# Cross-attention on 8 cores: queue orders of five engines changed, one small load moved to SyncE

### What does this kernel compute?

```python
qn  = layer_norm(x,   g_q,  be_q)          # x   (16, 224, 512)
kvn = layer_norm(ctx, g_kv, be_kv)         # ctx (16, 750, 384)
q, k, v = qn @ Wq.T + bq, kvn @ Wk.T + bk, kvn @ Wv.T + bv
attn = softmax(q @ k.T)                    # no scale, over 750 keys
out  = x + (attn @ v) @ Wd.T + bd          # (16, 224, 512) f32
```

### What does the change do?

Five queues are reordered; no arithmetic is added or removed. SyncE issues `vec_rows` first, in place of ScalarE. TensorE does all of `fold_w2` in one go with the turning of batch 1's peaks before its last quarter, `context(0, 0)` then starts in another PSUM bank (the first batch's p instead of batch 1's bias is what it waits for), and `spread_bias(1)`, `sum_p(0)` and `spread_rinv(0)` go into the middle of context groups. VectorE does batch 0's `lo_p` and `add_p` ahead of most of batch 1's `max_p`, both `join_p` late, and `invert(0)` ahead of two of the three `lo_w2`. GpSimd takes two `lo_rt` ahead of `rstd_z(0)` and one `lo_wvd` ahead of `rstd_z(1)`.

```diff
-C_PLACES = [[(7, 0), (7, N), (2, 0)], [(4, 0), (4, N), (5, 0)]]
+C_PLACES = [[(2, 0), (2, N), (7, 0)], [(4, 0), (4, N), (5, 0)]]
-RINV_PLACES = [(2, N), (6, 0)]
+RINV_PLACES = [(7, N), (6, 0)]
...
 # SyncE
+            sp.dma_start(vec_rows[:], vecs_in).then_inc(vec_rows_loaded, 16)
             load_wkq(0)
...
 # TensorE
-            def context(b, k):
+            def context(b, k, js=range(MT)):
                 if b == 0 and k == 0:
-                    pe.wait_ge(bias_row_ready, PB)
-                elif b == 0 and k == KC - 1:
                     pe.wait_ge(p_added[0], PF - 1)
+                elif b == 0 and k == KC - 1:
+                    pe.wait_ge(bias_row_ready, PB)
...
-            for e in range(EC):
-                fold_w2(0, e)
-            turn_top(1)
-            for k in range(1, KC):
+            for k in range(KC):
                 for e in range(EC):
                     fold_w2(k, e)
-                    if k == 1 and e == 1:
-                        spread_bias(1)
-            for k in range(KC):
-                context(0, k)
+                    if k == KC - 1 and e == 2:
+                        turn_top(1)
+            context(0, 0, range(PF))
+            spread_bias(1)
+            context(0, 0, range(PF, MT))
+            context(0, 1)
+            context(0, 2)
+            context(1, 0, range(PF))
             sum_p(0)
-            context(1, 0)
+            context(1, 0, range(PF, MT))
+            context(1, 1, range(PF))
             spread_rinv(0)
-            context(1, 1)
+            context(1, 1, range(PF, MT))
             sum_p(1)
...
 # ScalarE
-            act.dma_start(vec_rows[:], vecs_in).then_inc(vec_rows_loaded, 16)
...
-            take_bias(1)
             normalise_z(1, 4)
             normalise_z(1, 5)
-            exp_p(1, 0)
-            hi_p(1, 0)
-            copy_p(1)
             hi_z(1, 2)
-            for f in range(1, PF):
+            hi_w2(0)
+            take_bias(1)
+            for f in range(PF):
                 exp_p(1, f)
                 hi_p(1, f)
-            for k in range(KC):
-                hi_w2(k)
+                if f == 0:
+                    copy_p(1)
+            hi_w2(1)
+            hi_w2(2)
...
 # VectorE
-            for j in range(PF):
-                max_p(1, j)
             lo_p(0, 0)
-            for j in range(PF, MT):
+            max_p(1, 0)
+            lo_p(0, 1)
+            add_p(0, 1)
+            lo_p(0, 2)
+            add_p(0, 2)
+            for j in range(1, MT):
                 max_p(1, j)
             bias_p(1)
-            lo_p(0, 1)
-            add_p(0, 1)
+            lo_w2(0)
             for j in range(MT):
                 shift_p(1, j)
-            lo_p(0, 2)
-            add_p(0, 2)
-            join_p(0)
             lo_p(1, 0)
             lo_p(1, 1)
+            join_p(0)
+            lo_p(1, 2)
             add_p(1, 1)
-            lo_p(1, 2)
             add_p(1, 2)
             join_p(1)
+            invert(0)
+            lo_w2(1)
+            lo_w2(2)
...
 # GpSimd
+            lo_rt(1, 0)
+            lo_rt(1, 1)
             rstd_z(0)
-            for k in range(KC):
-                lo_rt(1, k)
+            lo_rt(1, 2)
+            lo_wvd(0)
             rstd_z(1)
-            for e in range(EC):
+            for e in range(1, EC):
                 lo_wvd(e)
```

More of the change, by code:

```diff
@@ L431, in spread_rinv @@
                 last.then_inc(rinv_filled, 1)
-            def context(b, k):
+            def context(b, k, js=range(MT)):
                 cols = slice(k * P, (k + 1) * P)
                 if b == 0 and k == 0:
+                    pe.wait_ge(p_added[0], PF - 1)
+                elif b == 0 and k == KC - 1:
                     pe.wait_ge(bias_row_ready, PB)
-                elif b == 0 and k == KC - 1:
-                    pe.wait_ge(p_added[0], PF - 1)
                 elif b == 1 and k == 0:
@@ L442, in context @@
                     pe.wait_ge(p_added[1], 1)
-                for j in range(MT):
+                for j in js:
                     if k == 0:
@@ L451, in context @@
                     last = nc.tensor.matmul(into, z_lo[b][0:MK, j, cols], pt_hi[b][:, j, :], start=False, stop=j == MT - 1)
-                last.then_inc(c_filled, 1)
+                if js[-1] == MT - 1:
+                    last.then_inc(c_filled, 1)
             def hidden(b, f):
@@ L885, in _ @@
                 shift_p(0, j)
-            for j in range(PF):
-                max_p(1, j)
             lo_p(0, 0)
-            for j in range(PF, MT):
+            max_p(1, 0)
[4 more added lines that the diff above has]
+            for j in range(1, MT):
                 max_p(1, j)
             bias_p(1)
-            lo_p(0, 1)
-            add_p(0, 1)
+            lo_w2(0)
             for j in range(MT):
                 shift_p(1, j)
-            lo_p(0, 2)
-            add_p(0, 2)
-            join_p(0)
             lo_p(1, 0)
             lo_p(1, 1)
+            join_p(0)
+            lo_p(1, 2)
             add_p(1, 1)
-            lo_p(1, 2)
             add_p(1, 2)
             join_p(1)
+            invert(0)
+            lo_w2(1)
+            lo_w2(2)
             for k in range(KC):
-                lo_w2(k)
-            invert(0)
+                scale_c(0, k)
             dot_c2(0)
+            for k in range(KC):
+                lo_c(0, k)
+            invert(1)
             dot_c2(1)
-            for b in range(PB):
-                for k in range(KC):
[L912 to L917, removed]
+            dot_c2(2)
+            for k in range(KC):
+                scale_c(1, k)
             dot_c2(3)
+            for k in range(KC):
+                lo_c(1, k)
             dve.wait_ge(x_cols_loaded, 16)
```

### Where does the old version spend its time?

How to read it: one execution, slowest core, us unless ns; L and a number is a source line. 1 busy time by engine, 2 the same in 40 slices (tenths; PEclk the granted TensorE clock), 3 DMA queues, 4 the chain that set the end, 5 groups by cost and what they waited for, 6 DMA issues and landing times.

```text
span 80.9 us, 1341 instructions; the slowest of 8 cores (78.7 to 80.9 us)
## 1 busy us (share of the span) xinstructions
PE 70.7 (87%) x455; PEld 60.2 (74%) x455; DVE 59.0 (73%) x158; ACT 42.3 (52%) x73; POOL 44.7 (55%) x57
## 2 busy tenths in 40 slices
PE   2755999999999999999999747999999599999920
PEld 2553555657779997999999316889999599999920
DVE  0006785962689998897498887899999998499420
ACT  3303307354999225899947999999800052430000
POOL 4013568659587079999999999999920000000000
PEclk9999999999999999999999999999999999999999
DMA  0699999999999349999983000000000000002434
GB/s 4 191 245 287 267 260 324 321 377 301 309 343 327 132 83 324 239 303 292 282 345 152 5 0 0 0 0 0 0 0 8 0 0 0 0 0 83 149 104 130
DMA packets 4191, 12.51 MB, mean 155 GB/s; under 512 B 477, under 2 KB 1527, under 8 KB 3799
## 3 DMA queue, kind: packets, MB, share of 16 engines
q1 hardware_dynamic: 4144, 12.40, 50.3%
q10 hardware_dynamic: 39, 0.01, 0.1%
HBM read 11.49 MB, written 0.92 MB: 153 GB/s over the span
## 4 chain that ended last, share of the span: by engine, by line
PE 47%; DVE 18%; ACT 17%; issue 9%; DMA 5%; DVEq 0%
PE ps L315 14%; PE ps L291 8%; PE ps L293 8%; PE ps L292 8%; DMA vec_rows<-in_vecs 5%; DVE z_stats L741 3%; DVE ps L776 3%; ACT z L550 3%; ACT xt_hi L532 3%; DVE pt_lo L655 3%; DVE p_sum L789 2%; ACT pt_hi L571 2%; ACT z_hi L555 2%; PE ps L449 2%; ACT ps L567 2%
## 5 line engine op out<-in xcount | busy, mean ns | idle before, releaser
L315 PE MATMUL ps<-wkc,wkq 128*128 128x385 f32 x32 | 13.1, 573 | 1.0 <-ACT wkc L522 1.0
L977 POOL TENSOR_TENSOR rt_lo<-raw_t,rt_hi 128x750 fp32r<-128x750 f32 x6 | 10.9, 1841 | 2.1 <-ACT rt_hi L540 2.1
L315 PEld LDWEIGHTS ps<-wkc,wkq 128*128 128x128 f32 x32 | 7.1, 228 | 6.3 <-issue 3.5
L982 POOL TENSOR_TENSOR z_lo<-z,z_hi 125x384 fp32r<-125x384 f32 x12 | 11.7, 1012 | 0.0
L449 PE MATMUL ps<-pt_hi,z_hi 125*128 125x224 f32 x36 | 10.1, 281 | 0.0
L291 PE MATMUL ps<-g_hi,rt_hi 128*125 128x224 f32 x36 | 10.0, 279 | 0.1
L450 PE MATMUL ps<-pt_lo,z_hi 125*128 125x224 f32 x36 | 9.9, 275 | 0.0
L451 PE MATMUL ps<-pt_hi,z_lo 125*128 125x224 f32 x36 | 9.9, 274 | 0.0
L292 PE MATMUL ps<-g_lo,rt_hi 128*125 128x224 f32 x36 | 9.8, 272 | 0.0
L293 PE MATMUL ps<-g_hi,rt_lo 128*125 128x224 f32 x36 | 9.8, 271 | 0.0
L988 POOL TENSOR_TENSOR wvd_lo<-wvd,wvd_hi 128x512 fp32r<-128x512 f32 (+1 forms) x8 | 8.9, 1158 | 0.0
(11 more groups left out here) (112 smaller groups left out, 187.4 us busy)
## 6 DMA issues: line engine op xcount, KB each, us to landing
z<-in_ctx SPq DMA_DIRECT2D x2, 1152.0 KB, 17.6
raw_t<-in_ctx_cols SPq DMA_DIRECT2D x6, 375.0 KB, 14.1
wkq<-in_wkq SPq DMA_DIRECT2D x4, 448.0 KB, 8.2
wvd<-in_wvd SPq DMA_DIRECT2D x4, 448.0 KB, 7.5
wd_rows<-in_wd_rows SPq DMA_DIRECT2D x1, 1024.0 KB, 13.0
x<-in_x SPq DMA_DIRECT2D x2, 448.0 KB, 9.6
x_cols<-in_x_cols SPq DMA_DIRECT2D x1, 896.0 KB, 12.1
out<-x_cols SPq DMA_DIRECT2D x8, 112.0 KB, 2.7
```

The lines of the kernel that those rows point to most:

```text
L315: last = nc.tensor.matmul(into, wkq[:, e, at:at + P], wkc[:, e, 0:KD + 1], start=start, stop=stop)
L977: nc.gpsimd.tensor_tensor(rt_lo[b][:, k, :], raw_t[b][:, k, :], rt_hi[b][:, k, :].bitcast(F32), ALU.subtract).then_inc(rt_split, 1)
L982: nc.gpsimd.tensor_tensor(z_lo[b][0:MK, j, :], z[b][0:MK, j, :], z_hi[b][0:MK, j, :].bitcast(F32), ALU.subtract).then_inc(z_split[b], 1)
```

### How fast was the old version?

| | |
|---|---|
| time, median of 3 runs | 83.23 us (83.04 to 83.67) |
| the profiled execution | 82.67 us, span of its slowest core (core 1) 80.9 us |
| spans of the 8 cores | 78.7 to 80.9 us |
| busy, share of the span | TensorE 87%, VectorE 73%, GpSimd 55%, ScalarE 52% |
| chain that ended last | TensorE 47%, VectorE 18%, ScalarE 17%, issue 9%, DMA 5% |

### What was predicted before the run?

TensorE was taken to set the end, so the gain is its removed idle time: 83.23 us less 2.0 from the fold on and 0.4 at the start gives 80.8 us, range 79.5 to 82.1.

### Faster or slower?

The kernel now needs 4.0% less time.

The changed kernel took 79.85 us (median of 4 runs, 79.64 to 80.18), the kernel before 83.16 us beside it. The ratio is 0.9595, with a 95% interval of 0.9543 to 0.9647: 3.3 us faster. The profiled execution took 80.18 us; the spans of its cores are 74.7 to 78.4 us, where they were 78.7 to 80.9.

The account below looks back on a forecast made before the run.

Parts of the forecast that it names:

- TensorE's idle time sets the gain: From 43.4 us on, the change is worth what it removes of TensorE's idle time, 1.92 us and 0.81 us in two stretches.
- GpSimd's wvd_lo some 2 us earlier: In GpSimd's queue, two lo_rt fill its 3.00 us wait before z_var, so wvd_lo ends some 2 us earlier.
- The peaks turned later: In TensorE's queue at the fold, batch 1's peaks are turned behind work that doesn't need them; no separate size given.
- join_p(0) in its plain 0.4 us: On VectorE, moved behind lo_p(1, 1), join_p(0) falls after z_lo's end and takes 0.4 us instead of 4.42.
- A gain of 2.0 us behind the start of the fold: From 43.4 us on, 2.73 us of TensorE idle time goes and new waits take back about 0.7.
- new waits at the peaks and at the second reciprocal: On TensorE, batch 1's peaks before the last fold and the second reciprocal behind lo_c take back about 0.7 us.
- A gain of 0.4 us at the start: vec_rows first in SyncE's queue ends TensorE's 1.17 us wait; first weights, issued some 0.4 us later, then limit.
- The faster pace of fold_a's weight loads: At the start, the pace of 0.32 us instead of 0.64 could come up to 1.2 us earlier; left to the range.
- The strongest way to a slower kernel: On VectorE, join_p(0) meets z_lo again ahead of lo_p(1, 2) and invert(0): about 3 us stall, 84.2 us; slower by over 1%: 0.03.

### Why was the prediction right, and where its terms were off?

**The main cause.** The 3.3 us come from TensorE's stops behind the start of fold_w2, and two of them were coupled. In the kernel before, TensorE stood 0.9 us in the fold for batch 1's peaks (the largest score of each softmax row), and VectorE's queue stood 4.42 us in join_p(0), an addition with both operands in SBUF, until GpSimd's row of z_lo had ended; that set when the reciprocal of batch 0's row sums was ready. With the turning of the peaks alone moved later in the kernel before, the time was 0.9949 of it: TensorE's wait for the peaks fell to 0.2 us and its wait for the reciprocal rose from 0.8 to 1.5 us. With the join alone moved it was 0.9974, as TensorE's granted clock fell behind the stop at the peaks in six of eight cores: those needed 34.3 to 34.6 us from the fold on, the two that kept 1.00 only 32.9. With both it was 0.9734 (0.9666 to 0.9801), well beyond the product of the two, 0.992. The other part is GpSimd's order: with it alone put back in the changed kernel, 1.4% of the time returned (ratio 0.9738 against 0.9595), as TensorE again waited 1.0 us for wvd_lo. From the start of the fold to the start of the last output addition the cores took 34.33 us before, 32.29 with turn and join moved, 32.04 with all of the change but GpSimd's order, 30.91 with all of it. So 2.0 us are turn and join, 1.1 GpSimd's order, and 0.25 the rest of the reordering, which no run took apart; the end of VectorE's queue (scale_c, lo_c, invert(1), dot_c2) belongs to it, which the change reorders too though the diff as cut doesn't show it.

**TensorE's idle time sets the gain.** Right in kind. The prediction read 1.92 us at the fold and 0.81 us at the reciprocal from the busy times of two stretches; TensorE is busy throughout both after, but the time fell by 3.3 us, more than their sum of 2.73. It took them as separate terms; that the one fed the other, and that removing either alone gives 0.5% or less, it did not say.

**GpSimd's wvd_lo some 2 us earlier, as two lo_rt fill its wait before z_var.** Right: it ended 1.9 us after the fold's start instead of 4.0.

**The peaks turned later, behind work that doesn't need them.** Right: TensorE's wait for them fell from 0.9 to 0.2 us.

**join_p(0) in its plain 0.4 us once it lies behind z_lo.** Right: 0.38 us. In all eight cores of the kernel before the join had ended 0.23 to 0.26 us after z_lo, which the traces alone show. The Trainium skill, "SBUF — State Buffer", section "Who interferes with whom", says that a VectorE instruction with two SBUF inputs contends with a GpSimd instruction that reads SBUF; the same page's "Summary: rules for kernel authors" says that the second to issue blocks until the first finishes. That the join was blocked while z_lo ran agrees with the trace. How long does not: the join stood 4.42 us, and 8.49 us in one core when it was put early, while one z_lo instruction takes 1.0 us (11.69 us for 12); the measurement decides, it can stand over many of them.

**A gain of 2.0 us behind the start of the fold.** Too small; it measured 3.4. This is the term that was mis-sized, in three ways. First, the prediction took 0.7 us off for new waits at the peaks and at the second reciprocal; 0.2 us of a wait for the peaks is all that the view of TensorE's waits has. Second, it priced a stop at its idle time. TensorE's same 234 matmuls of this stretch counted 31.22 us of busy time before and 30.64 after, at a granted clock of 1.00 in both, as the last matmul ahead of a stop shows its full 0.40 us though in a row the next one starts after 0.23. These two make the 3.1 us by which the cores that had kept their clock became faster (34.0 to 30.9). Third, it read the slowest core alone, in which the clock had stayed at 1.00. Five of eight cores had a granted clock of 0.72 to 0.86 in the five microseconds in which TensorE stopped; they had no wait for the reciprocal and still took 34.5 us, 0.5 more than the others, which adds 0.3 us to the mean gain.

**A gain of 0.4 us at the start, from the small vectors' load on SyncE.** Not seen. The vectors were turned 0.5 us earlier (3.42 us, before 3.91, means of the cores), but VectorE then stood for the first weights, which the same queue now issues later, and fold_a began at 7.05 us, before 7.03. With the load put back to ScalarE alone the ratio was 0.962 against 0.9595, with intervals that mostly overlap, and the kept profiles at the full clock put fold_a 0.12 us earlier on average, less than they scatter. The prediction named the limit, the weights, and still counted a gain. The faster pace of fold_a's weight loads, left to the range there, began at 9.8 to 13.0 us in the cores before and anywhere from the first load on (6.5 us, two cores) to 14.0 us after; the fold's start did not come earlier for it in the mean (42.65 us against 42.35).

**The strongest way to a slower kernel**, that the join meets z_lo again, did not come about: in the change it starts at 59.36 us, z_lo has ended at 57.98. That it is a real danger was shown by moving the join up in the changed kernel, to where z_lo has just begun: three of four executions took 87.69 to 89.99 us, with one or two cores held up, and the fourth 80.74. The stall was larger than the 3 us of the prediction, 8.49 us, and TensorE's granted clock fell to 0.50 behind it.

The two errors, 1.4 us too little behind the fold's start and 0.4 us too much at the kernel's start, partly cancel and leave the time at the low side of the range, 79.85 us against 80.8. That it still lies inside is in part luck: the room below 80.8 us had been left for a faster pace of fold_a's weight loads, which gave the mean nothing.

What stays open: why the join, moved up in the changed kernel, was served within z_lo's row after 0.80 to 1.21 us in seven cores and stood to its end in one, while in the kernel before it stood in all eight; and why, with the same stops of TensorE, the clock fell in some cores and stayed in others.

### What carries over to other kernels?

When two waits of the bottleneck engine are coupled, each alone can look worthless to remove: take both away before judging either. Price a stop by how far apart the starts of the instructions around it are, not by the idle time alone. An instruction whose row is ten times as long as its twin's (4.42 against 0.39 us) is standing, so look at what the neighbour engine does at its end, and put it where that neighbour is done. And read the granted clock of all cores, not of the slowest alone: short stops of TensorE can cost again as clock (here 1.4 to 1.6 us for 1.9 us of stops, with the join out of the way).

### What did the runs show of the hardware that was not expected?

- Stops of 1.9 us in all within 5.6 us went with a lower granted clock in five of eight cores of the same program (0.72 in core 2 from 45 to 50 us, 1.00 in core 1), between its two levels of 1.2 and 2.4 GHz. With the wait for the peaks cut from 0.9 to 0.2 us no core lost it: in ten executions none of 80 cores had a mean clock below 0.98, where 79 of 152 had in the kernel before. The Trainium skill, "TensorE: Matmul & The Clock Gate", section "Part 1: The HAM clock gate", has the gate follow how busy TensorE has been; the rows agree, each single stop here being of 1.0 us or less.
- Behind the one stop of 8.7 us the granted clock was 0.50 from 56 to 62 us, 0.67 in the next four and 1.00 from 66 us on, and the stretch took 42.0 us where the cores beside it took 31.7 to 32.2.
- In four of the runs the chip granted 0.81 of the clock from about 20 us to the end, in all cores of the profiled executions, and less behind a stop in four cores of one of them; the kernel before took 91.4 us. In a few other executions two neighbouring cores had a mean of 0.96 to 1.00 while the six others had 0.83 to 0.85: with the small load put back, cores 0 and 1 spanned 75.9 and 77.4 us and cores 2 and 3 83.7 and 85.9. At 0.81 the same edit had another worth: the turn alone gave 1.7% (0.983), at the full clock 0.5% (0.9949).
- The same VectorE addition beside the same row of GpSimd took 0.8 to 1.2 us in seven cores and 8.49 us in one, so that the kernel's time varied from 80.74 to 89.99 us. Where GpSimd's row had a gap of 0.5 us, it took its plain 0.39.
